# A Pool memset of 512 words a partition after every four gathers, in a graph attention kernel

## The edit

Pool gets a tile `pace` of 512 words a partition, which nothing reads, and a semaphore. After each four gathers it waits until its memset of the group before is counted, adds one to a semaphore that nobody waits for, and writes `pace` with zeros. This is done for all 806 groups.

```diff
+PACE = 512
+PACED = 1
...
+        pace = sb("pace", [P, PACE], F32)
...
+        s_paced = sem("pool_paused")
...
+            def pause(n):
+
+                wait(pool, s_paced, n)
+                pool.sem_inc(s_passed, 1)
+                pool.memset(pace[:, :], 0.0).then_inc(s_paced, 1)
+
             pool.wait_ge(s_src_0, 16)
...
             for g in range(FIRST):
                 for k in range(TILES):
                     gather(rows_0[:, g, k, :], src_0[:, g * TILES + k:g * TILES + k + 1], s_rows_0[g])
+                if g % PACED == PACED - 1:
+                    pause(g // PACED)
...
                     for k in range(TILES):
                         at = r * TILES + k
                         gather(rows[:, r, k, :], src_i[:, w, at:at + 1], s_rows[r])
+                    if r % PACED == PACED - 1:
+                        pause((RING * i + r + FIRST) // PACED if isinstance(i, int) else
+                              RING // PACED * i + (r + FIRST) // PACED)
```

## What the kernel has to compute

```python
h = node_features @ Wn + bn
q = node_features @ Wq + bq
k = node_features @ Wk + bk
v = node_features @ Wv + bv
eh = edge_features @ We + be
attn_in = jnp.concatenate([q[src], k[tgt], eh], axis=-1)
hmid = jax.nn.leaky_relu(attn_in @ A1 + b1, SLOPE)
scores = jax.nn.leaky_relu(hmid @ A2 + b2, SLOPE)
w = jax.nn.softmax(scores.mean(axis=-1), axis=0)
out = jax.ops.segment_sum(w[:, None] * v[tgt], src, num_segments=num_nodes)
y = h + out
# y is layer-normed with gamma and beta, added to x, and layer-normed again
```

## Baseline

| | |
|---|---|
| median of 3 runs | 4157.31 us (4154.15 to 4158.07) |
| profiled execution | 4160.95 us, span 4159.1 us |
| PE busy | 2996.7 us (72%) |
| PE weight loads busy | 1461.3 us (35%) |
| DVE busy | 1408.0 us (34%) |
| ACT busy | 751.6 us (18%) |
| POOL busy | 3097.4 us (74%) |
| granted TensorE clock, mean | 0.886 of full |
| chain that ended last | POOL 70%, issue 23%, DMA 2%, PE 2% |

### Its profile

How to read it: one execution, slowest core, us unless ns; L and a number is a source line. 1 busy time by engine, 2 the same in 40 slices (tenths; PEclk the granted TensorE clock), 3 DMA queues, 4 the chain that set the end, 5 groups by cost and what they waited for, 6 DMA issues and landing times.

```text
span 4159.1 us, 58367 instructions
## 1 busy us (share of the span) xinstructions
PE 2996.7 (72%) x10213; PEld 1461.3 (35%) x10416; DVE 1408.0 (34%) x3449; ACT 751.6 (18%) x1268; POOL 3097.4 (74%) x3270
## 2 busy tenths in 40 slices
PE   6777777777777777767777777777777777777775
PEld 4333333333333333333333333333333333333332
DVE  5334443433444444444432222222222222222223
ACT  3111111111111111111111111111111111111111
POOL 5777777777777777777777777777777777777775
PEclk8989889889989889898899889889888989889897
DMA  6334343434444443434333333333333333333332
GB/s 186 114 117 121 116 120 117 118 117 119 119 118 117 117 121 116 122 116 121 117 110 108 104 103 108 103 104 108 104 108 103 104 107 103 104 107 103 108 103 62
DMA packets 311865, 467.39 MB, mean 112 GB/s; under 512 B 88001, under 2 KB 153665, under 8 KB 311698
## 3 DMA queue, kind: packets, MB, share of 16 engines
q1 hardware_dynamic: 207138, 254.92, 20.5%
q0 software_dynamic: 103328, 211.82, 17.4%
q10 hardware_dynamic: 1360, 0.20, 0.0%
HBM read 446.78 MB, written 19.86 MB: 112 GB/s over the span
## 4 chain that ended last, share of the span: by engine, by line
POOL 70%; issue 23%; DMA 2%; PE 2%; POOLq 1%; DVE 1%; ACT 0%; SPq 0%; DVEq 0%
POOL rows L500 70%; DMA rows<-pq_dram,src_i 2%; PE banks L713 1%; POOLq L514 1%; PE banks L692 0%; PE banks L724 0%; POOLq L515 0%; PE banks L658 0%; DMA xa<-in_x_chunks_dram 0%; PE banks L733 0%; DVE spans L821 0%; DVE rows L815 0%; DVE pk_rest L811 0%; PE banks L700 0%; POOL pk L495 0%
## 5 line engine op out<-in xcount | busy, mean ns | idle before, releaser
L500 POOL DMA_INDIRECT rows<-pq_dram,src_i x3200 | 3034.3, 948 | 975.2 <-issue 965.4
L926 DVE SCALAR_TENSOR_TENSOR hidden<-banks,bias_col,sloped 128x512 f32<-128x512 f32 x806 | 605.0, 751 | 2448.2 <-ACT sloped L612 1360.6
L713 PE MATMUL banks<-ident,rows 128*128 128x128 f32 x3224 | 572.9, 305 | 1068.4 <-DMA rows<-pq_dram,src_i 1060.2
L612 ACT ACTIVATE sloped<-banks,bias_col 128x512 f32<-128x512 f32 x806 | 553.9, 687 | 3292.3 <-PE banks L713 3292.3
L692 PE MATMUL banks<-hidden,a_wide 128*128 128x512 f32 x1612 | 976.1, 692 | 0.3 <-DVE hidden L926 0.3
L724 PE MATMUL banks<-edge,w_fold 128*128 128x512 f32 x1612 | 957.7, 680 | 19.4 <-DMA edge<-in_edges_dram 19.4
L713 PEld LDWEIGHTS banks<-ident,rows 128*128 128x128 f32 x3224 | 398.9, 153 | 1398.2 <-DMA rows<-pq_dram,src_i 1329.7
L733 PE MATMUL banks<-onehot,pk 128*128 128x512 bf16 x2216 | 656.4, 403 | 12.0 <-issue 1.5
L733 PEld LDWEIGHTS banks<-onehot,pk 128*128 x2418 | 255.2, 106 | 665.5 <-issue 583.0
L724 PEld LDWEIGHTS banks<-edge,w_fold 128*128 128x128 f32 x1612 | 339.4, 221 | 378.6 <-issue 358.8
L909 DVE TENSOR_SCALAR onehot<-dst_b,iota_f 128x512 bf16<-128x512 uint16 x806 | 294.1, 365 | 9.1 <-DMA dst_b<-in_dst_pairs_dram 8.1
(11 more groups left out here) (133 smaller groups left out, 622.2 us busy)
## 6 DMA issues: line engine op xcount, KB each, us to landing
dst_b<-in_dst_pairs_dram SPq DMA_DIRECT2D x403, 256.0 KB, 3.7
edge<-in_edges_dram SPq DMA_DIRECT2D x403, 256.0 KB
rows<-pq_dram,src_i POOLq DMA_INDIRECT x3200, 2.5
xa<-in_x_chunks_dram SPq DMA_DIRECT2D x25, 256.0 KB, 3.5
pq_dram<-rows SPq DMA_DIRECT2D x25, 256.0 KB, 2.8
node_x<-in_x_blocks_dram SPq DMA_DIRECT2D x100, 64.0 KB
node_r<-in_x_rows_dram SPq DMA_DIRECT2D x100, 64.0 KB
y_dram<-node_y SPq DMA_DIRECT2D x100, 64.0 KB
```

The lines of the kernel that those rows point to most:

```text
L500: pool.indirect_dma_start(to, None, pq_dram, bass.IndirectOffsetOnAxis(at, 0)).then_inc(s, 16)
L612: act.activation(sloped[:, h, :], pre[2 * slot + h], ACT.Identity, bias=bias_col[:, 1:2], scale=SLOPE).then_inc(s_sloped, 1)
L713: last = pe.matmul(pre[2 * slot + h][:, k * P:(k + 1) * P], four[k], ident[:, :], is_transpose=True, start=False, stop=(k == TILES - 1), s ...
L926: dve.scalar_tensor_tensor(out=hidden[:, j, :], in0=pre[j], scalar=bias_col[:, 0:1], in1=sloped[:, h, :], op0=ALU.add, op1=ALU.max).then_i ...
```

## Expected

Pool's stream of gathers and their issue was taken to set the end; 806 memsets of 0.50 us add 403 us to the unchanged time, giving 4560 us, range 4390 to 4690.

## Measured

Slower: a run takes 7.9% more time than it did.

The kernel with the memsets takes 4484.97 us (median of eight runs, lowest to highest 4482.14 to 4487.81) against 4158.40 us before (eight runs, 4154.15 to 4161.28): 326.6 us more, ratio 1.0785, 95% interval 1.0773 to 1.0797. That is 0.405 us for each of the 806 groups.

What follows compares the result with a forecast made beforehand.

Steps and rivals of the forecast that it cites:

- What bounds the kernel: Pool from about 150 us to 4116 us: 3,200 gathers hold 3034.3 us of work, 965.4 us of issue; TensorE waits for rows.
- The memset comes in series with the gathers: In Pool's own order, one memset behind every four gathers comes on top of them: 806 x 0.50 = 403 us.
- The strongest way to no slowdown: The gathers' 1.25 us is an issuing-side rate hiding another Pool operation; time stays 4157 us; chance 0.05 of staying within 0.2%.
- The size of the memset: On Pool, 512 words take 0.45 to 0.55 us, estimated from memsets of 128 and 26 words.
- the 0.30 us gap before a gather stays whole: On Pool, the 0.30 us issue stays once before each gather, with the memset on top: 403 us.
- the other case, with the whole gap hidden: On Pool, the next gather's issue runs under the memset: only 0.20 us a group, some 160 us; no separate chance.
- The dearer case, a memset of 0.6 to 0.8 us: On Pool, a gap ahead of the memset or VectorE's work lengthens it: up to 640 us; no separate chance.
- No regain elsewhere: Gathers are not stretched by crowding: those standing alone at the end take 945 to 976 ns too; chance of faster 0.02.

## Afterwards

### Why the prediction was right, and where its size was off

**The main cause.** Pool is the engine that sets the end: it issues 3,224 indirect DMAs one behind another, 1.25 us from start to start, and nobody else is waited for. The 806 memsets stand in the same order of work. Each took 0.549 us (442.6 us in all), and the gather behind it started 0.165 us later instead of 0.305, which gave back 112.0 us. The difference, 331 us, accounts for the measured loss of 326.6 us (4158.4 to 4484.97 us, ratio 1.0785). With the memset taken out, and a wait and the semaphore increment kept, the kernel took 4159.88 us beside 4160.4 us; with 1 word it took 4158.94 us, with 1024 words 4823.41 us. The time follows the memset's length, once that is longer than the 0.14 us.

**What bounds the kernel: right.** The prediction said that gathers and their issue were 93% of the chain and that TensorE waited for rows, not Pool for TensorE. After the change gathers, memsets and issue hold the chain (52%, 10% and 35% of the span), and the gathers still take 948 ns each. The stream of gathers starts at 78 us, not at about 150 as the prediction had it; its sum didn't use that number.

**The memset comes in series with the gathers: right.** The strongest way to no slowdown was that the 1.25 us is a rate of the issuing side, under which another Pool operation runs free. That holds only up to some 0.14 us: a memset of one word was free, but behind one of 512 the gather starts 0.165 us after the memset ends.

**The size of the memset: 9% too low.** The prediction worked out 0.45 to 0.55 us and used 0.50, from memsets of 128 and 26 words at the start of the kernel. The measured means are 0.123 us for 1 word, 0.228 for 128, 0.549 for 512 and 0.969 for 1024: 0.82 ns a word between the last two, 0.84 between 128 and 512. The 128-word memsets at the start, at 0.195 us, are shorter than the same size between gathers. The Trainium skill, in GPSIMD Engine Reference, section Elementwise — side-by-side cycle accounting, gives 1.03 cycles an element for simple loops that a port bounds, and in its Specifications a clock of 1.2 GHz: by those, if a memset is such a loop, an estimate of 0.86 ns a word. The measured slope agrees within 5%.

**The step that failed: that the 0.30 us gap before a gather stays whole.** The prediction put the memset wholly on top, 806 x 0.50 = 403 us, and priced the other case, with the whole gap hidden, at 160 us. It lies between: 0.14 us of the gap runs under whatever Pool does ahead, 0.165 us doesn't. 806 x (0.549 - 0.14) = 330 us. The two errors of size have opposite signs, -0.05 us and +0.14 us a group, and leave the forecast 75 us high. The hit didn't hang on their opposite signs: either error alone would have given 4600 or 4450 us, inside the range too.

**The dearer case, a memset of 0.6 to 0.8 us: it did not come, though one of its causes is there.** The prediction named two: a gap ahead of the memset, and VectorE's work holding it up. The gap is nothing (0.3 us in all). The median memset took 0.543 us and the longest 0.698. Of the 806, 78 took over 0.573 us, and 77 of these ran beside a VectorE `tensor_scalar`; together the 78 took 4 us more than at the median.

**What the gap is made of, as far as it was shown.** The next gather starts after the longer of two times: 0.31 us behind the last gather's end, or 0.165 us behind the end of what stands between. For 1 word: 0.12 + 0.19 = 0.31 us, no cost. For 128 words behind every gather: 0.228 + 0.165 - 0.305 = 0.088 us each, and 5 ns more for each gather, 300 us for 3,224; measured 296 us (4456.08 beside 4160.4 us). For 1024 words: 0.969 + 0.165 - 0.305 = 0.829 us, 668 us for 806; measured 663 us. So Pool has some 0.14 us of free time between any two gathers. Which part of the machine fills the 0.31 us wasn't tried, nor whether operations other than a memset get the same 0.14 us.

**No regain elsewhere: right.** The prediction held that gathers are not stretched by crowding, so that spacing them out wins nothing back. Their mean stayed at 948 ns with a memset behind every fourth, and was 954 ns with one behind each.

### What to carry to other kernels

On the engine that sets the end, an added operation costs its own length less what the gap it falls into can hide (shown here for memsets alone), so read the gap on both sides and ask which part of it is free. Here up to 0.14 us between two indirect DMAs was free and each word beyond cost 0.82 to 0.84 ns: small work in many gaps was cheaper (296 us) than the same work in one piece (327 us). Take an operation's time from a row between the same neighbours where there is one; 128 words took 0.195 us at the kernel's start and 0.228 us between gathers.

### What the runs showed of the hardware that was not expected

**Pool's work and a VectorE operation hold each other up.** The one-hot rows of VectorE (`tensor_scalar`, 512 elements of 2 bytes) have a mean of 365 ns with a memset of 1 word, 432 ns with 512 and 619 ns with 1024. The mean hides that only some are hit: the medians are 345, 354 and 354 ns, the longest 580, 883 and 1889 ns. The three rows, in the order of 1, 512 and 1024 words, each from its own kernel:

```profile
L924 DVE TENSOR_SCALAR onehot<-dst_b,iota_f 128x512 bf16<-128x512 uint16 x806 | 294.0, 365 | 9.6 <-DMA dst_b<-in_dst_pairs_dram 8.6 <-issue 1.0
```

```profile
L924 DVE TENSOR_SCALAR onehot<-dst_b,iota_f 128x512 bf16<-128x512 uint16 x806 | 348.4, 432 | 10.2 <-DMA dst_b<-in_dst_pairs_dram 9.3 <-issue 0.9
```

```profile
L924 DVE TENSOR_SCALAR onehot<-dst_b,iota_f 128x512 bf16<-128x512 uint16 x806 | 499.1, 619 | 9.5 <-DMA dst_b<-in_dst_pairs_dram 8.6 <-issue 0.9
```

A case from the timeline of the kernel with 1024 words: the one-hot is 1.62 us long and ends 0.15 us behind the memset.

```profile
3139.73 1.62 DVE L924 TENSOR_SCALAR onehot<-dst_b,iota_f 128x512 bf16<-128x512 uint16 x1
3140.23 0.97 POOL L511 MEMSET pace<- 128x1024 f32 x1
```

So it goes for 213 of the 214 one-hots over 600 ns there: they end 0.15 us behind a memset. The gathers do it too, for a shorter time. In the kernel before, which has no such memset, the longest one-hot took 595 ns and ended 0.12 us behind a gather:

```profile
1947.81 0.94 POOL L500 DMA_INDIRECT rows<-pq_dram,src_i  x1 [0.30 <-issue]
1948.28 0.59 DVE L909 TENSOR_SCALAR onehot<-dst_b,iota_f 128x512 bf16<-128x512 uint16 x1
```

It goes the other way as well. With 128 words behind every gather, the median memset took 0.219 us. Of the 3,224, 296 took over 0.249 us, and each of these ran beside a one-hot or the same VectorE operation into `extra`. One such pair (L531 is the memset):

```profile
3005.57 0.34 DVE L925 TENSOR_SCALAR onehot<-dst_b,iota_f 128x512 bf16<-128x512 uint16 x1
3005.70 0.36 POOL L531 MEMSET pace<- 128x128 f32 x1
```

The Trainium skill, in SBUF — State Buffer, section Who interferes with whom, says that VectorE in a two-port mode, which `tensor_scalar` can enter, and GpSimd lock each other out for a whole instruction. The longer one-hots and the longer memsets agree in kind; that it is this lock isn't shown, as no run took VectorE's operation out of that mode. VectorE's 128x512 f32 operation into `hidden` stayed at 751 ns in all three. The longer one-hots didn't reach the end here: VectorE was busy for a third of the span and holds 1% of the chain. The longer memsets did, as they stand in Pool's stream: those beside VectorE's operation took 4 us more than the median in all with 512 words, and 23 of the 296 us with 128 words behind every gather.

**TensorE's granted clock fell with the pace.** Its mean was 0.886 of full before, 0.857 with 512 words and 0.828 with 1024. In the kernel after, TensorE waited 4.01 us for rows ahead of 3006.90 us; in the stretch from 3006 to 3012 us, behind most of that wait, the clock was 0.50, the lower level of 1.2 GHz, against 1.00 and 0.94 in the two stretches ahead (start and end, length, busy us of each engine, clock, DMA share, GB/s):

```profile
2990.00:3000.00 10.00, 6.26 (x25) 2.87 (x24) 3.25 (x5) 1.95 (x3) 8.13 (x10) 1.00 0.34 100
3000.00:3006.00 6.00, 2.89 (x11) 1.23 (x11) 1.14 (x2) 0.69 (x1) 4.64 (x6) 0.94 0.40 123
3006.00:3012.00 6.00, 5.10 (x12) 2.82 (x13) 1.43 (x3) 0.69 (x1) 4.92 (x6) 0.50 0.22 63
```

The two matmuls that read `hidden` took 1.92 us there, and 1.02 us in the stretch from 2990 us, at full clock. That adds to TensorE's busy time (2996.7 us before, 3138.3 us after) and not to the kernel's, since TensorE waits for rows anyway.
